# K's normalisation, split and turn: VectorE with the norm weights and DMA transposes in place of TensorE turns

### What is the reference?

```python
x = x + cross_attention(layernorm(x), ctx, mask)      # x (2, 256, 512), ctx (2, 512, 512), f32
x = x + ffn(layernorm(x))                             # dense 512 -> 512, rows chosen by 64 clusters

# cross_attention: 32 query heads, 8 key/value heads, head width 128
q = rmsnorm(heads(x @ q_proj_w.T), q_norm_w)          # w * v / sqrt(mean(v*v) + eps), over a head
k = rmsnorm(heads(ctx @ k_proj_w.T), k_norm_w)
v = heads(ctx @ v_proj_w.T)
scores = q @ k.T / sqrt(128) + mask
out = merge(softmax(scores) @ v) @ o_proj_w.T
```

### What does the change do?

K's inverse roots and the product of both norm weights (held on every partition as a row of 128) are applied by VectorE in one operation for each head, four of 128x128 for a half tile. ScalarE copies the normalised K to an fp16 high part and VectorE subtracts it for the low part, both in SBUF, in a buffer that lies over the third and fourth slots of the score ring. SyncE's queue then issues two DMA transposes of 128x512 for each half tile, which write `kT`. The TensorE turns are gone, and the order of the K and V parts on ScalarE and VectorE is changed. Semaphore declarations and the host's layout of the norm weights are left out below.

```diff
@@ -161,7 +161,7 @@
...
         S = [bank("scores0"), bank("scores1"), bank("scores2"), bank("scores3")]
-        TR = S[2:4]
+        k_parts = ring[:, 2:4].bitcast(F16).rearrange("p b (s n) -> p b s n", s=2)
         QP, QTB, PV, OP = bank("q_proj"), bank("q_turn"), bank("pv"), bank("o_proj")
@@ -239,8 +240,8 @@
...
-            sp.dma_start(qk_w[:, 0:1], qw_d).then_inc(norm_w_loaded, 16)
-            sp.dma_start(qk_w[:, 1:2], kw_d).then_inc(norm_w_loaded, 16)
+            sp.dma_start(qk_w[:, 0], qw_d.partition_broadcast(P)).then_inc(norm_w_loaded, 16)
+            sp.dma_start(qk_w[:, 1], kw_d.partition_broadcast(P)).then_inc(norm_w_loaded, 16)
@@ -257,8 +258,22 @@
...
             load_weights(stage[:, WO_STAGE], wo_d[0].rearrange("p h n -> p (h n)"), wo_loaded)
+
+            def turn_k(t, half):
+
+                sp.wait_ge(k_lo, HALVES * t + half + 1)
+                for s in (HI, LO):
+                    sp.dma_start_transpose(kT[:, s, t, half * GH:(half + 1) * GH], k_parts[:, half, s]
+                                           ).then_inc(kT_landed[half], 16)
+
+            for t in range(LN_TILES):
+                for half in range(HALVES):
+                    turn_k(t, half)
             sp.wait_ge(wq_lo, C)
             load_weights(stage[:, WQ_STAGE], wq_d[1], wq_loaded)
+            for t in range(LN_TILES, T):
+                for half in range(HALVES):
+                    turn_k(t, half)
@@ -348,13 +363,6 @@
...
-            def k_turn(t, half):
-                n = HALVES * t + half
-                pe.wait_ge(k_normed, n + 1)
-                if past(n, 2):
-                    pe.wait_ge(k_lo, n)
-                turn(TR[half], normed[:, half]).then_inc(kT_done, 1)
-
             def x_turn(tt):
@@ -381,29 +388,23 @@
             with pe.Fori(1, LN_TILES) as t:
                 pe.wait_ge(ctx_lo, t + 1)
                 k_proj(t, 0)
-                k_turn(t - 1, 1)
                 v_proj(t, 0)
                 k_proj(t, 1)
-                k_turn(t, 0)
                 x_turn(t - 1)
                 v_proj(t, 1)
             with pe.Fori(LN_TILES, T - 1) as t:
                 pe.wait_ge(ctx_lo, t + 1)
                 k_proj(t, 0)
-                k_turn(t - 1, 1)
                 first_q_proj(t - LN_TILES)
                 v_proj(t, 0)
                 k_proj(t, 1)
-                k_turn(t, 0)
                 v_proj(t, 1)
                 first_q_turn(t - LN_TILES)
...
             pe.wait_ge(ctx_lo, T)
             k_proj(T - 1, 0)
-            k_turn(T - 2, 1)
             first_q_proj(2)
             k_proj(T - 1, 1)
-            k_turn(T - 1, 0)
...
             def q_proj(v, tt, q, parity, chunks):
                 if chunks[0] == 0:
@@ -424,8 +425,9 @@
...
                     pe.wait_ge(k_normed, NK - 1 + h)
-                else:
-                    pe.wait_ge(k_lo, NK - 3 + h)
+                if isinstance(i, int) and i in (0, R * QB):
+                    for landed in kT_landed:
+                        pe.wait_ge(landed, 2 * 16 * TB * (1 + i // (R * QB)))
                 b = tt // QB
@@ -484,8 +486,6 @@
...
                             v_proj(T - 1, 0)
-                        if first_group and (tt, h) == (0, 1):
-                            k_turn(T - 1, 1)
                         if first_group and (tt, h) == (0, 3):
@@ -603,9 +603,13 @@
...
             def k_part(t, half):
-                act.wait_ge(kT_done, HALVES * t + half + 1)
-                nc.scalar.activation(kT[:, HI, ds(t, 1), half * GH:(half + 1) * GH].rearrange("p o g k -> p (o g k)"),
-                                     TR[half][:], ACT.Copy, scale=qk_w[:, 3:4]).then_inc(k_hi, 1)
+                turned = held(act, 2 * 16 * t)
+                act.wait_ge(k_normed, HALVES * t + half + 1)
+                if isinstance(t, int) and t == 0:
+                    act.wait_ge(wv_lo[1], C)
+                else:
+                    act.wait_ge(kT_landed[half], turned)
+                nc.scalar.copy(k_parts[:, half, HI], normed[:, half]).then_inc(k_hi, 1)
@@ -631,11 +635,10 @@
...
             k_square(0, 1)
-            act.wait_ge(qk_w_ready, 1)
-            k_part(0, 0)
             act.wait_ge(ctx_loaded[2], 16)
...
                 split_ctx(k, k)
+            k_part(0, 0)
             v_part(0, 1)
@@ -647,16 +650,16 @@
                 act.wait_ge(wq_loaded[k], 16)
             with act.Fori(1, LN_TILES) as t:
                 k_square(t, 0)
+                v_part(t, 0)
                 k_part(t - 1, 1)
-                v_part(t, 0)
                 w_scale(WQ_STAGE, t - 1, wq_scaled)
                 k_square(t, 1)
-                k_part(t, 0)
                 x_part(t - 1, QTB, xT_done, t)
                 act.wait_ge(ctx1_loaded, 16)
                 split_ctx(t + TB - 1, t - 1)
                 w_high(q_slot[0], WQ_STAGE, t - 1, wq_hi, wq_scaled, t)
                 v_part(t, 1)
+                k_part(t, 0)
             act.wait_ge(mask_loaded, 16)
             nc.scalar.activation(mask[:], mask[:], ACT.Copy, scale=-S_SCALE).then_inc(mask_ready, 1)
@@ -671,12 +674,12 @@
...
             with act.Fori(LN_TILES, T - 1) as t:
                 k_square(t, 0)
-                k_part(t - 1, 1)
                 first_q_square(t - LN_TILES)
                 v_part(t, 0)
+                k_part(t - 1, 1)
                 k_square(t, 1)
+                v_part(t, 1)
                 k_part(t, 0)
-                v_part(t, 1)
                 first_q_part(t - LN_TILES)
             k_square(T - 1, 0)
             k_part(T - 2, 1)
@@ -836,14 +839,15 @@
...
                 dve.wait_ge(k_rms, n + 1)
-                if past(n, 2):
-                    dve.wait_ge(kT_done, n - 1)
-                scale_rows(half, S[half], normed[:, half]).then_inc(k_normed, 1)
+                for h in range(R):
+                    last = nc.vector.scalar_tensor_tensor(normed[:, half, h * HEAD:(h + 1) * HEAD], S[half][:, h * HEAD:(h + 1) * HEAD],
+                                                          rms[:, half, h:h + 1], qk_w[:, 0], ALU.mult, ALU.mult)
+                last.then_inc(k_normed, 1)
...
                 dve.wait_ge(k_hi, HALVES * t + half + 1)
-                at = lambda s: kT[:, s, ds(t, 1), half * GH:(half + 1) * GH].rearrange("p o g k -> p (o g k)")
-                low_part(at(LO), TR[half][:], qk_w[:, 3:4], at(HI)).then_inc(k_lo, 1)
+                nc.vector.tensor_tensor(k_parts[:, half, LO], normed[:, half], k_parts[:, half, HI],
+                                        ALU.subtract).then_inc(k_lo, 1)
@@ -857,10 +861,8 @@
...
             dve.wait_ge(norm_w_loaded, 32)
-            nc.vector.tensor_tensor(qk_w[:, 2:3], qk_w[:, 0:1], qk_w[:, 1:2], ALU.mult).then_inc(qk_w_step, 1)
-            dve.wait_ge(qk_w_step, 1)
-            nc.vector.tensor_scalar(qk_w[:, 3:4], qk_w[:, 2:3], -K_SCALE, None, ALU.mult).then_inc(qk_w_ready, 1)
-            dve.wait_ge(qk_w_ready, 1)
+            nc.vector.scalar_tensor_tensor(qk_w[:, 0], qk_w[:, 0], -K_SCALE, qk_w[:, 1],
+                                           ALU.mult, ALU.mult).then_inc(qk_w_ready, 1)
             k_sum(0, 0)
@@ -890,7 +892,6 @@
...
                 nc.vector.bn_stats(ln_stats[:, 0], row(acc, tt)).then_inc(ln_step, 1)
-                k_low(t - 1, 1)
                 counted = held(dve, 2 * t - 1)
@@ -900,15 +901,16 @@
                 nc.vector.tensor_scalar(ln_var[:, 0:1], ln_mv[:, 0, 1:2], EPS, X_SCALE ** -2,
                                         ALU.add, ALU.mult).then_inc(ln_var_ready, 1)
                 v_low(t, 0)
+                k_low(t - 1, 1)
                 dve.wait_ge(ln_rstd_ready, t)
                 nc.vector.tensor_scalar(ring[:, 0], row(acc, tt), ln_mv[:, 0, 0:1], ln_rstd[:, 0:1],
                                         ALU.subtract, ALU.mult).then_inc(xn_ready, 1)
                 k_sum(t, 1)
-                k_low(t, 0)
                 k_norm(t, 1)
                 x_low(tt, QTB, t)
                 ctx_low(t + TB - 1, t - 1)
                 v_low(t, 1)
+                k_low(t, 0)
@@ -973,6 +975,8 @@
...
                 dve.wait_ge(mask_ready, 1)
+                if isinstance(i, int) and i in (2, 3):
+                    dve.wait_ge(kT_landed[i - 2], 2 * 16 * T)
                 dve.wait_ge(scores_done, scored)
```

More of the change, by code:

```diff
@@ L133, in build @@
         inv_wide = sb("inv_wide", [P, R], F32)
-        qk_w = sb("qk_w", [P, 4], F32)
+        qk_w = sb("qk_w", [P, 2, HEAD], F32)
         ln_stats = sb("ln_stats", [P, TT, 6], F32)
@@ L189, in build @@
         ident_zeroed, ident_ready, consts_ready = sem("ident_zeroed"), sem("ident_ready"), sem("consts_ready")
-        mask_ready, qk_w_step, qk_w_ready = sem("mask_ready"), sem("qk_w_step"), sem("qk_w_ready")
+        mask_ready, qk_w_ready = sem("mask_ready"), sem("qk_w_ready")
         cluster_ready, one_hot_ready = sem("cluster_ready"), sem("one_hot_ready")
@@ L194, in build @@
```

(8 more changed lines are left out.)

### What does the profiler show before the change?

The page is one execution under the profiler, slowest core; times in us unless marked ns, Lnnn a source line. Parts: engine busy times, 40 slices in busy tenths (PEclk is TensorE's granted clock), DMA queues, the critical chain, the costliest instruction groups (busy, mean ns, idle before and its releaser), DMA issues.

```text
span 473.8 us, 8693 instructions
## 1 busy us (share of the span) xinstructions
PE 445.3 (94%) x2129; PEld 205.3 (43%) x2129; DVE 399.2 (84%) x842; ACT 285.4 (60%) x690; POOL 254.9 (54%) x326
## 2 busy tenths in 40 slices
PE   4799999999759999999999999999999999997994
PEld 1255554455324444444444444444444444443441
DVE  4976665557888999899999989999998999988686
ACT  1344444347667677777767777776777777674320
POOL 5733333325866666666666666666666666563200
PEclk9999999999999999999999999999999999999999
DMA  7952002001999998999989999898989987668502
GB/s 240 378 186 84 0 0 89 1 1 24 190 172 173 167 195 168 190 183 170 180 175 180 178 186 180 165 178 177 178 170 185 188 164 147 124 127 121 97 1 89
DMA packets 180518, 68.70 MB, mean 145 GB/s; under 512 B 167632, under 2 KB 167760, under 8 KB 180368
## 3 DMA queue, kind: packets, MB, share of 16 engines
q1 hardware_dynamic: 180496, 68.45, 70.7%
HBM read 26.22 MB, written 1.05 MB: 58 GB/s over the span
## 4 chain that ended last, share of the span: by engine, by line
PE 83%; DVE 7%; issue 4%; POOL 2%; ACT 1%; DMA 1%; DVEq 0%; SPq 0%; POOLq 0%
PE o_proj L464 17%; PE pv L447 16%; PE scores L431 15%; PE scores L325 8%; PE q_turn L417 7%; PE q_proj L417 7%; PE o_proj L325 4%; PE pv L325 4%; DVE w_parts L808 2%; PE scores L552 2%; PE q_proj L325 2%; PE scores L331 1%; POOL stage L1228 1%; DVE stage L983 1%; DMA stage<-in_wk 1%
## 5 line engine op out<-in xcount | busy, mean ns | idle before, releaser
L1228 POOL TENSOR_SCALAR stage<-ring,inv_total 128x512 f16<-128x512 f32 x128 | 96.5, 754 | 116.2 <-DVE inv_total L970 115.8
L707 ACT ACTIVATE ring<-ring,neg_max 128x512 f32<-128x512 f32 x128 | 92.3, 721 | 76.6 <-DVE neg_max L977 76.6
L983 DVE SCALAR_TENSOR_TENSOR stage<-ring,inv_wide,stage 128x512 f16<-128x512 f32 x128 | 127.4, 996 | 3.3 <-POOL stage L1228 3.2
L431 PE MATMUL scores<-kT,qT 128*128 (+1 forms) x384 | 103.8, 381 | 4.9 <-DMA qT<-stage 4.9
L977 DVE CUSTOM_DVE_ANT_0 ring<-scores,mask 128x512 f32<-128x512 f32 x128 | 87.4, 683 | 17.6 <-PE scores L431 17.6
L447 PE MATMUL pv<-ctx_mem,vals 128*128 128x512 f16 x384 | 93.9, 382 | 2.7 <-DMA ctx_mem<-stage 2.2
L464 PE MATMUL o_proj<-w_parts,stage 128*128 128x512 f16 x384 | 92.4, 379 | 2.9 <-DVE stage L808 1.9
L1173 POOL TENSOR_TENSOR w_parts<-stage,w_parts 128x512 f16<-128x512 f32 (+1 forms) x68 | 79.2, 1166 | 6.0 <-issue 1.0
L431 PEld LDWEIGHTS scores<-kT,qT 128*128 128x128 f16 x384 | 37.5, 98 | 50.1 <-DMA qT<-stage 5.4
L447 PEld LDWEIGHTS pv<-ctx_mem,vals 128*128 (+1 forms) x384 | 37.6, 98 | 49.3 <-issue 5.1
L464 PEld LDWEIGHTS o_proj<-w_parts,stage 128*128 128x128 f16 x384 | 37.1, 98 | 49.0 <-DVE stage L808 2.9
(11 more groups left out here) (98 smaller groups left out, 498.5 us busy)
## 6 DMA issues: line engine op xcount, KB each, us to landing
stage<-in_wq SPq DMA_DIRECT2D x36, 256.0 KB, 3.8
stage<-in_wo SPq DMA_DIRECT2D x32, 256.0 KB, 3.9
stage<-in_wk SPq DMA_DIRECT2D x8, 256.0 KB, 6.0
ctx_mem<-stage SPq DMA_TRANSPOSE x128, 3.3
stage<-in_wv SPq DMA_DIRECT2D x4, 256.0 KB, 5.3
ring<-in_wv SPq DMA_DIRECT2D x4, 256.0 KB, 7.2
acc<-in_x SPq DMA_DIRECT2D x1, 1024.0 KB, 10.1
stage<-in_ctx SPq DMA_DIRECT2D x1, 1024.0 KB, 5.2
```

The costliest lines, as they stand in the source:

```text
L431: last = nc.tensor.matmul(S[h][:], qT[:, tt, a, h * P:(h + 1) * P], kT[:, s, b * TB:(b + 1) * TB, ds(g, 1), :].rearrange("p t o k -> p t ( ...
L707: nc.scalar.activation(ring[:, h], ring[:, h], ACT.Exp, bias=neg_max[:, h:h + 1], scale=-1.0, accum_out=total[:, h:h + 1]).then_inc(exp_re ...
L983: nc.vector.scalar_tensor_tensor(probs[:, h, LO], ring[:, h], inv_wide[:, h:h + 1], probs[:, h, HI], ALU.mult, ALU.subtract).then_inc(p_lo, 1)
L1228: nc.gpsimd.tensor_scalar(probs[:, h, HI], ring[:, h], inv_total[:, h:h + 1], P_SCALE, ALU.mult, ALU.mult).then_inc(p_hi, 1)
```

### What were the times without the change?

| what | value |
|---|---|
| median of three runs | 477.52 us (476.6 to 477.62) |
| the profiled execution's own time | 475.59 us |
| its span in the profile | 473.8 us, granted clock 0.994 |
| TensorE busy (matmul) | 445.3 us, 94% |
| VectorE busy | 399.2 us, 84% |
| ScalarE busy | 285.4 us, 60% |
| GpSimd busy | 254.9 us, 54% |
| chain that ended last | TensorE 83%, VectorE 7%, issue 4%, GpSimd 2% |
| transposes of 128x1024 fp16 on SyncE's queue | 128 issues, 3.3 us from issue to landing (median) |

### Faster or slower?

Run time went up by 1.3%.

The changed kernel takes 483.08 us (median of four runs, 481.88 to 485.29) beside 477.14 us for the kernel before in the same runs: ratio 1.013, 95% interval 1.0091 to 1.0169, slower by about 5.9 us. The profiled execution took 483.07 us, with a span of 481.3 us and a granted clock of 0.988.

What follows compares the result with a forecast made beforehand. TensorE was taken to set the pace from 21.7 to about 113 us. From 477.5 us, 3.2 off for turns, 1.1 added at attention's start and 0.2 off for the early wait gave 475.2 us, range 472.5 to 478.2.

Steps and rivals of the forecast that it cites:

- The step that failed: From 21.7 to about 113 us: VectorE and ScalarE have idle time, so their added work costs nothing by itself.
- The x row's wait in the layer-norm tiles: Four layer-norm tiles: the normalised row is ready after about 5.9 us, so TensorE waits 0.7 us for it.
- K's low part ahead of the row: Layer-norm tiles: VectorE does K's low part before the normalised x row, about 0.6 us.
- What was to be left of it: Layer-norm tiles: of 0.88 us a tile some 0.15 us is left as gain, 0.6 us in four tiles.
- The four normalising operations: K's normalisation on VectorE: four 128-wide operations for one, three more starts, an estimated 0.2 us.
- The q tiles: The two q tiles keep the full gain of the removed K turns, 0.88 us each.
- The last tile and the entry to attention: Last tile gains about 0.88 us; the third mask-and-max waits for two transposes landing at about 116.6 us, 1.1 us late.
- The way to slower that was named: Attention's start: four last transposes land one after another, holding the fourth mask-and-max 6.5 us, giving 480.8 us; slower overall 0.19.
- The start: Start of the kernel: the early wait for the weight product may give 0.2 us back.

### Why was the prediction wrong?

The forecast was 475.2 us, a gain of 2.3 us; the kernel took 483.08 us, a loss of 5.9 us.

**The main cause.** The first DMA transposes of K stand in SyncE's queue behind about 3 MB of loads. They were issued at 35.08 us and landed at 43.76 us. ScalarE, which may not overwrite the buffer before that, stood still for 4.97 us and held back tile 2's squares, and through them the root, the normalisation and the x row: TensorE waited 4.28 us, and its next projection took 3.64 us instead of 2.59 us at the lower clock. Between the x turns of tile 1 and of tile 3 the kernel after lost 5.2 of the 7.5 us by which the two profiles differ. With the first transposes moved ahead of those loads and nothing else changed, the kernel took 477.64 us: 5.4 of the 5.9 us came back.

**The step that failed** is the sentence that VectorE and ScalarE have idle time in the stretch up to attention, where TensorE sets the pace, so that their added work costs nothing by itself. It weighed their work and not what the work has to wait for. ScalarE's new copy waits for a transfer, and it stands in ScalarE's program ahead of the squares that feed TensorE. The prediction followed transposes only at the entry to attention, where the diff has a wait in plain sight, and not in the first tiles, where the order of SyncE's program already showed the loads ahead of them. The Trainium skill, "DMA: Bandwidth & Descriptors", section "Queues, rings and completion order", says that SyncE's DMAs run on one row of rings and that each DMA engine consumes descriptors in ring order. By that rule transposes behind 3 MB land late; the trace agrees, with up to 7.2 us from a transpose's issue to its landing here and 2.5 us as the median of all 32.

**The x row's wait in the layer-norm tiles** was forecast at 0.7 us a tile, and 0.74 us was measured in tiles 3 and 4. That they agree is partly luck, as the two parts of the wait were sized wrong in opposite directions: the longer normalisation put the row off by 0.44 us and not by 0.2 us, and K's low part ahead of the row by 0.44 us and not by 0.6 us (with either of them taken away the wait was 0.30 us). What was to be left of it, 0.15 us a tile, was not: the period is 11.76 us against 11.66 us. After the wait, the x turn takes 0.66 us on the chain instead of 0.44 us. Writing the x row ahead of K's low part took 1.8 us off (481.31 us).

**The four normalising operations** were sized at 0.07 us for each further start, 0.82 us together. They start 0.26 us apart and hold VectorE for about 1.05 us, against 0.61 us for the single one. The Trainium skill, "VectorE: DVE Perf Modes", section "The TRN2 errata", has a fixed cost for each instruction that reads SBUF and advises tiles of at least 512 elements. The trace agrees: each operation, which reads K from PSUM and the weights from SBUF, takes 43% of the single one's time for a quarter of its elements. On the kernel before, with TensorE's turns kept, this part alone cost 0.7 us (477.95 us, ratio 1.0004 to 1.0026).

**The q tiles** gave what was forecast: from the x turn of tile 4 to the q turn of tile 6 the kernel after is 1.69 us shorter, where 1.76 us was expected.

**The last tile and the entry to attention** were to give 0.9 us by the last tile's turns and to lose 1.1 us by two transposes ahead of the third mask-and-max, 0.2 us in all. They lost 1.2 us, by another way. The third mask-and-max began only 0.13 us after the end of the reciprocal ahead of it. But from tile 6's q turn to the first probabilities the kernel after is 0.85 us longer (14.88 us against 14.03), not shorter by the last tile's turns: VectorE and GpSimd set the time there, with each normalisation 0.44 us longer. The second probabilities came 0.4 us later still. The way to slower that was named, four landings one after another that hold the fourth mask-and-max for 6.5 us, did not occur: it began at 125.68 us with VectorE busy up to it, no further behind than the steps around it.

**The start** was to gain 0.2 us and lost 1.2 us up to tile 0's second V projection. GpSimd waited 1.60 us for the first V weights against 0.30 us before; with the broadcast norm weight loads moved behind them that wait was gone. TensorE's first matmul was at 7.75 us against 6.72 us before. It lay between 6.74 and 7.79 us in the kernels with those loads, and at 7.75 us also with them moved, so it is not put down to the change.

**Without the stall** the change still gains nothing: 7 us of turns are gone from TensorE, and the time is that of the kernel before (ratio 0.9999 to 1.0029). In the profile of the kernel with the first transposes moved ahead the start costs 0.9 us, the stretch from tile 0's second V projection, at the lower clock, to tile 1's x turn 1.7 us, tiles 2 to 4 0.1 us each, the q tiles give 1.7 us and the entry takes 0.85 us. The sum is the 2.1 us by which its first probabilities come later.

**Open.** The stall and VectorE's longer normalisation overlap: with one operation in place of four, the weights left out, the kernel took 478.86 us, 4.2 us less. With the 5.4 us of the moved transposes that is more than the whole loss, and how the gain divides was not separated. The kernel after falls another 0.6 us behind between the 13th and the 25th step of attention, and the kernels with VectorE's part alone and with only the x row ahead of K's low part fall 0.7 and 0.8 us behind there. In these three profiles the mean granted clock from 126 to 156 us was 0.89; in the five others, that of the kernel before among them, it was 0.94. What kept it lower is open.

### What carries over to other kernels?

When work moves from an engine to a DMA queue, read the program of the engine that issues it: what is ahead of the new transfer in that queue, and who stands still in program order until it lands. A buffer used again at once turns one late transfer into a stall of every engine behind it, and moving a few lines can be worth more than the change itself. Matmuls taken off the pacing engine pay only as far as the next input was already there; here the x row had 0.8 us of slack in a tile (ready at 43.77 us, turned at 44.58 us), the turns were 0.88 us, and the change made the row later as well.

### What did the runs show of the hardware?

TensorE's granted clock fell in one place or in another. In the three profiles with a K turn between tile 0's second K and second V projection (one of them the kernel with only that turn put back, idle 1.09 us before and 0.54 us after it) that V projection took 2.76 or 2.77 us. In the five without the turn TensorE was idle for 2.2 to 2.3 us ahead of it. It then took 4.45 us in three of them (mean granted clock 0.86 from 21 to 33 us, so part of it at 1.2 in place of 2.4 GHz), and 2.76 us in the two others, whose clock fell after the later stall (0.86 from 45 to 57 us). With one profile of each kernel this does not show that the gap brought the fall. And the kernel in which the 1.69 us were won back took as long as the one without the turn (477.68 us beside 477.64 us).

A DMA transpose of 128x512 fp16 occupies SyncE's queue for 1.27 us (median of 32), no less than one of 128x1024 in attention (1.23 us, median of 128). Two half-sized ones so hold the issuing queue about twice as long as one of full size.
